# One order of steps for the whole encoder, forget gates in PSUM with c in SBUF, and decoder operations moved

## The chip, the cores and the metric

The kernel runs on one core of one Trainium2 chip. The metric is device time in microseconds (us) of one execution; the time before is the median of three runs, 1788.76 us (1788.23 to 1789.52). Engines: PE multiplies matrices, VectorE (DVE) and ScalarE (ACT) work on tiles of 128 partitions, GpSimd (POOL) gathers rows by DMA and computes powers, SyncE (SP) issues the other transfers.

## The reference

A small language model tower on tokens x of 16 sequences by 512 positions, in three parts, all in fp32. `gathered = emb[clip(x + offsets)]` takes nine neighbouring rows of a table per token, `einsum('btkh,ohk->bto', gathered, W) + b` makes 64 features of them. Then an encoder and decoder of LSTMs with 128 units on the normalized features:

```
z = xw + h @ U ;  i, f, g, o = split(z)
c = sigmoid(f) * c + sigmoid(i) * tanh(g) ;  h = sigmoid(o) * tanh(c)
```

A forward and a backward LSTM run over all 512 steps and give their last h. The decoder LSTM takes both as a constant input, runs 512 steps and gives `dec @ Wo + bo`, added to the features. Last, on the normalized sum, a mixture of six experts (three layers of 64), of which a router picks the best two per token with softmax weights; their sum is added.

## The kernel before, in words

Units lie on the partitions, so a step of one LSTM is a 128x16 tile per gate. The recurrent product is done in fp16 parts (hi and lo of the weights and of h): hi h against both weights, then lo h against hi. `recur` (L580) issues for each gate two products that need hi h and, last, one that needs low h; the forget gate's bank `z_f` is finished first, then the three others in `z_igo`. What does not depend on h (bias and x W) is put into the banks ahead by `seed_input` (L596), four steps at a time.

A step of one direction goes round the engines. ACT reads the forget gate (`gf`, L392), then i and g (`gi`, `gfc`), then o. DVE multiplies gate and old c into `gfc` (forget, L990), makes c by a scan over pairs (cell, L999). ACT takes tanh of c (L408). DVE makes h in fp16 (`hhi`, hidden, L1005), h in fp32 (L1007) and their difference (`hlo`, low, L1016). PE's next `recur` waits for hi and low. In the texts "f" and "b" behind an operation name the forward and backward direction; "hi f" is the fp16 h of the forward one.

The order on each engine is written out by hand, and each engine's queue is strictly in order; semaphores carry the dependences. Three stages:

- First half of the encoder, steps 0 to 255, in half-steps (`front`, `hide`, `pair` on DVE, L1028 to L1059; `pair` on PE, L661, and on ACT, L456): the two directions are half a step apart, and between PE's products of one direction and of the other stand seeds and a piece of the embedding. c, tanh and h are in SBUF (`own`). The embedding of a chunk of 128 tokens takes four steps; it runs some chunks ahead. PE transposes the gathered rows (L640, L643), ACT and DVE split them into fp16 parts `rT_hi` and `rT_lo` (L423 to L429, L899), PE multiplies 15 products with the convolution's weights, DVE adds the bias (hx, L914), makes mean and variance (L919, L923), GpSimd the reciprocal root (L333), DVE the normalized `xn32` (L936), ACT and DVE its parts `xn` (L437, L909), PE transposes them (L632) and ACT copies the result to `xT` (L441), which the seeds read. In the last eight steps ACT and DVE also split the decoder's weights (`dec_hi`, `dec_lo`).
- Second half, steps 256 to 511, in whole steps (`pair_apart`, L467, L685, L1061): PE does both directions' products one behind the other and then both seeds; DVE does forget and cell of f and of b, then hidden and low of f and of b. c, tanh and h lie in PSUM (`late`, in the banks pA and pB, free by then), the forget gate in SBUF.
- Decoder (`chunk`, L1110), 64 chunks of eight steps, with forget gate, c, tanh and h in PSUM and a copy of c in SBUF (`keep`, L1012) for the next forget. The experts' work of the two chunks before is spread over the steps s = 0 to 7 in front of hidden and behind low: y1 (L1123), its statistics (L1163, L1128), `ve` (L1179), GpSimd's root (L374), `fx` (L1131), PE's transposition of fx (L803) and the layers, `m8`, `dl`, GpSimd's power `ex` (L376), its sum `exs` (L1139), the reciprocal (L1182) and the routing.

Of the kernel before, what the change touches and what calls it, by code (L numbers as in the profile page):

```python
# [46 lines left out]
def tower(nc, ids, table, conv_w, conv_b, w_in, u_in, bias, bias_d, wd, ud, wo,  # L47
          r_w1, r_b1, r_w2, r_b2, e_w1, e_b1, e_w2, e_b2, e_w3, out):
    with ExitStack() as ctx:
# [100 lines left out]
        late = [cell_bank(x)[0:3] + (gf[d][:],) for d, x in enumerate((pA, pB))]  # L150
# [40 lines left out]
        e_t01 = sem("e_t01")  # L191
# [12 lines left out]
        s_late = sem("s_late")  # L204
# [3 lines left out]
        ai = [sem("ai_f"), sem("ai_b")]  # L208
# [202 lines left out]
        def _(act):  # L411
            act.wait_ge(dh[1], 1)


            nc.scalar.activation(tc[0][:], h32[1][:], ACT.Sigmoid).then_inc(ao[1], 1)
            def embed(h, r, q, t, n, x):

                c = r + SEED * q
                if t:
                    if h == 2:  # L420
                        act.wait_ge(e_t01, c + SEED)
                        act.wait_ge(e_conv, c + SEED * 5)
# [827 lines left out]
```

## Time and profile before

| | us |
|---|---|
| median of three runs | 1788.76 |
| the profiled execution, its own time | 1790.13 |
| its span, first to last instruction | 1788.3 |
| PE busy, share of the span | 1534.9, 86% |
| DVE busy | 1462.3, 82% |
| ACT busy | 1088.9, 61% |
| POOL busy | 257.0, 14% |

Matmuls are pipelined, so their bars overlap; on DVE and ACT a bar begins before the one ahead has ended, too. Times are from the span's start. The granted clock of PE reads 0.5, the lower of its two levels (1.2 GHz), in every slice of the page but the first; the DMA engines read one tenth busy in the first half and nothing after it.

### The profile page before, as it was taken

How to read it: one execution, taken by the hardware profiler on the slowest of the kernel's cores; microseconds unless marked ns; L12 is line 12 of the kernel's file. 1: busy time of each engine (PE TensorE's matmuls, PEld its weight loads, DVE VectorE, ACT ScalarE, POOL GpSimd, SP SyncE). 2: the span in 40 equal slices, each digit the busy share in tenths (PEclk: the TensorE clock that was granted, in tenths of full speed). 3: DMA queues.
4: the chain of work that ended last, by engine and by line, in shares of the span. 5: the costliest groups of instructions: out<-in, count | busy, mean ns of one | idle time of the engine just before them, and what ended most of it. 6: DMA issues, size and time to landing. Idle time of an engine off the chain costs nothing.

```text
span 1788.3 us, 78618 instructions
## 1 busy us (share of the span) xinstructions
PE 1534.9 (86%) x25216; PEld 1294.7 (72%) x25216; DVE 1462.3 (82%) x10524; ACT 1088.9 (61%) x8720; POOL 257.0 (14%) x337
## 2 busy tenths in 40 slices
PE   6999999999877777777768888888888888888887
PEld 5888888888666666666656777777777777777776
DVE  6999999999788888888877777777777777777776
ACT  5777777777666666666654555555555545555553
POOL 4222222222000000000001111111111111111111
PEclk7555555555555555555555555555555555555555
DMA  4111111111000000000000000000000000000000
GB/s 121 40 40 40 40 44 42 40 40 34 3 1 0 0 0 0 0 0 0 0 1 3 2 3 2 2 3 2 3 2 2 3 2 2 3 2 3 2 2 4
DMA packets 17738, 23.81 MB, mean 13 GB/s; under 512 B 12710, under 2 KB 12711, under 8 KB 17703
## 3 DMA queue, kind: packets, MB, share of 16 engines
q0 software_dynamic: 5120, 18.88, 3.7%
q1 hardware_dynamic: 12582, 4.50, 1.0%
q8 instruction: 18, 0.29, 0.1%
q14 instruction: 18, 0.14, 0.0%
HBM read 21.27 MB, written 2.10 MB: 13 GB/s over the span
## 4 chain that ended last, share of the span: by engine, by line
DVE 37%; issue 32%; PE 15%; POOL 9%; ACT 7%; DVEq 0%; POOLq 0%; DMA 0%; ACTq 0%
PE z_igo_f L571 7%; POOL ex L376 6%; DVE gfcf L990 5%; DVE hhif L1005 4%; PE z_f_f L571 3%; DVE pB L999 3%; DVE pA L999 3%; DVE gfcb L990 3%; DVE rT_lo L899 3%; DVE csb L999 3%; PE z_igo_b L571 3%; ACT gff L392 2%; ACT tcb L408 2%; DVE h32b L1007 2%; POOL rstd L374 2%
## 5 line engine op out<-in xcount | busy, mean ns | idle before, releaser
L571 PEld LDWEIGHTS z_igo_f<-hhif,hi 128*128 128x128 f16 x3072 | 225.6, 105 | 301.2 <-DVE hhif L1005 297.7
L571 PE MATMUL z_igo_f<-hhif,hi 128*128 128x16 f16 x3072 | 311.4, 182 | 135.4 <-DVE hhif L1005 125.4
L571 PE MATMUL z_igo_f<-hhif,lo 128*128 128x16 f16 x3072 | 288.3, 175 | 0.0
L392 ACT ACTIVATE z_f_b<-z_f_f 128x16 f32<-128x16 f32 x512 | 86.0, 168 | 247.9 <-PE z_f_f L571 246.1
L571 PE MATMUL z_igo_f<-hlof,hi 128*128 128x16 f16 x3072 | 233.8, 175 | 0.0
L571 PEld LDWEIGHTS z_igo_f<-hhif,lo 128*128 128x128 f16 x3072 | 231.7, 109 | 0.2
L990 DVE TENSOR_TENSOR gfcf<-z_f_b,csf 128x16 f32<-128x16 f32 x512 | 89.5, 175 | 147.4 <-ACT z_f_b L392 133.5
L403 ACT ACTIVATE gof<-z_igo_f 128x16 f32<-128x16 f32 x1024 | 196.6, 192 | 0.0
L571 PE MATMUL z_f_f<-hlof,hi 128*128 128x16 f16 x1024 | 195.1, 190 | 0.0
L394 ACT ACTIVATE gif<-z_igo_f 128x16 f32<-128x16 f32 x1024 | 189.6, 185 | 0.0
L395 ACT ACTIVATE gfcf<-z_igo_f 128x16 f32<-128x16 f32 x1024 | 184.5, 180 | 0.0
L571 PE MATMUL z_f_f<-hhif,lo 128*128 128x16 f16 x1024 | 178.6, 174 | 0.0
L571 PE MATMUL z_f_f<-hhif,hi 128*128 128x16 f16 x1024 | 178.6, 174 | 0.0
L571 PEld LDWEIGHTS z_igo_f<-hlof,hi 128*128 128x128 f16 x3072 | 171.1, 108 | 0.0
L376 POOL TENSOR_TENSOR ex<-ebase,dl 128x8 f32<-128x8 f32 x64 | 105.4, 1647 | 442.1 <-DVE dl L1136 442.1
L392 ACT ACTIVATE gff<-z_f_f 128x16 f32<-128x16 f32 x512 | 92.9, 181 | 114.0 <-PE z_f_f L571 113.9
L408 ACT ACTIVATE z_f_b<-z_f_b 128x16 f32<-128x16 f32 x512 | 86.0, 168 | 117.2 <-DVE z_f_b L999 116.9
L571 PE MATMUL z_igo_b<-hhib,hi 128*128 128x16 f16 x1536 | 153.3, 181 | 3.0
L571 PE MATMUL pB<-fxT,w 128*128 128x128 f32 x512 | 149.2, 448 | 4.1 <-ACT fxT L550 0.4
L571 PE MATMUL z_igo_b<-hhib,lo 128*128 128x16 f16 x1536 | 144.2, 175 | 0.0
L374 POOL TENSOR_TENSOR rstd<-ve,halfneg 128x1 f32<-128x1 f32 x64 | 34.9, 545 | 740.1 <-DVE ve L1179 740.1
L999 DVE TENSOR_TENSOR_SCAN z_f_b<-gif,gfcf 128x32 f32<-128x32 f32 x512 | 118.9, 232 | 17.6
(257 smaller groups left out, 6594.3 us busy)
## 6 DMA issues: line engine op xcount, KB each, us to landing
out_h<-yout SPq DMA_DIRECT2D x64, 32.0 KB
rows<-in_table,idx_c POOLq DMA_INDIRECT x58, 3.5
raw<-in_L_attn_Wd SPq DMA_DIRECT2D x2, 256.0 KB, 3.4
raw<-in_L_attn_Uf SPq DMA_DIRECT2D x1, 256.0 KB, 3.1
raw<-in_L_attn_Ub SPq DMA_DIRECT2D x1, 256.0 KB, 4.6
raw<-in_L_attn_Wf SPq DMA_DIRECT2D x2, 128.0 KB, 5.4
raw<-in_L_attn_Wb SPq DMA_DIRECT2D x2, 128.0 KB, 6.4
raw<-in_L_attn_Ud SPq DMA_DIRECT2D x1, 256.0 KB, 2.8
```

Of the source, the lines that this page charges most:

```text
L374: nc.gpsimd.tensor_tensor(rstd[:], ve[:], halfneg[:], ALU.pow).then_inc(f_rstd, 1)
L376: nc.gpsimd.tensor_tensor(ex[:], ebase[:], dl[:], ALU.pow).then_inc(f_ex, 1)
L392: a.activation(home[d][3], z_f[d][:, k * B:(k + 1) * B], ACT.Sigmoid, scale=1 / S).then_inc(af_, 1)
L394: a.activation(gi[d][:, :, 1], z[:, 0:B], ACT.Sigmoid, scale=1 / S)
L395: a.activation(gfc[d][:, :, 0], z[:, B:2 * B], ACT.Tanh, scale=1 / S).then_inc(ai_, 1)
L403: nc.scalar.activation(go[d][:], z[:, 2 * B:3 * B], ACT.Sigmoid, scale=1 / S).then_inc(ao_, 1)
L408: nc.scalar.activation(t_, c_[:, :, 1], ACT.Tanh).then_inc(at_, 1)
L571: return nc.tensor.matmul(o, l, r, start=start, stop=True, skip_group_check=True)
L899: v.scalar_tensor_tensor(out=rT_lo[0:rows_k, q, cols], in0=src, scalar=SX, in1=rT_hi[0:rows_k, q, cols], op0=ALU.mult, op1=ALU.subtract).t ...
L990: v.tensor_tensor(gfc[d][:, :, 1], home[d][3], (late if home is late else own)[d][0][:, :, 1], ALU.mult).then_inc(dp_, 1)
L999: v.tensor_tensor_scan(c_.rearrange("p b k -> p (b k)"), gi[d][:].rearrange("p b k -> p (b k)"), gfc[d][:].rearrange("p b k -> p (b k)"), ...
L1005: v.scalar_tensor_tensor(out=hhi[d][:, s, :], in0=go[d][:], scalar=HS, in1=t_, op0=ALU.mult, op1=ALU.mult).then_inc(dhi_, 1)
```

## The change

The half-step order goes, and all 512 encoder steps use one `pair` on each engine. On PE both products stand first, then the seeds, then one slot of the embedding with index r = 0 to 3; on ACT the slot stands behind the second tanh; on DVE a slot is spread over four places of the step. The 15 products of the convolution are cut 5 and 10 (r = 1 and 3). The xn transposition moves from pB to pA, and DVE's `rT_lo` of the last row block is cut into two halves. In the second half the forget gate goes to PSUM (`late = [cell_bank(pA), cell_bank(pB)]`), forget reads c from SBUF, and `keep` copies it there. In the decoder ve, fx, exs and the reciprocal change places.

```
-        late = [cell_bank(x)[0:3] + (gf[d][:],) for d, x in enumerate((pA, pB))]
+        late = [cell_bank(pA), cell_bank(pB)]
...
+def embed(r, i, q, t, n, x):
+    c = i + SEED * q
+    if r == 0 and t:
+        act.wait_ge(e_conv, c + SEED * 5)
         act.wait_ge(e_xnT, c + SEED * 4)
+        nc.scalar.activation(rT_hi[:, q, 0:2 * P], pA[:, 0:2 * P], ACT.Copy, scale=SX).then_inc(e_hi, SEED // 2)
+    if r == 1 and t:
+        act.wait_ge(e_c1, c + SEED)
+        nc.scalar.activation(rT_hi[:, q, 4 * P:5 * P], pB[:, 0:P], ACT.Copy, scale=SX).then_inc(e_hi4, SEED)
+    if r == 1 and x:
...
+        if t:
+            act.wait_ge(e_lo0, c + SEED)
+        else:
+            act.wait_ge(e_xnT, c + SEED * 4)
+        nc.scalar.activation(xT[:, bass.ds(col, P)], pA[:, 2 * P:2 * P + P // 2].bitcast(F16), ACT.Copy).then_inc(e_xT, SEED)
+    if r == 2 and t:
+        act.wait_ge(e_tr, c + SEED * 7)
+        nc.scalar.activation(rT_hi[:, q, 2 * P:4 * P], pA[:, 2 * P:4 * P], ACT.Copy, scale=SX).then_inc(e_hi, SEED // 2)
+    if r == 3 and n:
+        act.wait_ge(e_xn32, c + SEED * 5)
+        nc.scalar.activation(xn[:, 0:D], xn32[:], ACT.Copy).then_inc(e_xnhi, SEED)
+    if r == 1 and n:
...
+        act.wait_ge(e_hx, c + SEED * 5)
+        nc.scalar.activation(h1[:].rearrange("p c d -> p (c d)")[:, bass.ds(col, D)], hx[:], ACT.Copy).then_inc(e_h1, SEED)
...
+def pair(i, home, t, norm, x, prep=False):
...
+        act_step(0, s, home, zi[0], zf[0], af[0], dp[0], ao[0], n)
+        act_step(1, s, home, zi[1], zf[1], af[1], dp[1], None, n)
+        act_cell(0, home, at[0], dc[0], n)
         act_out(1, s, ao[1])
+        act_cell(1, home, at[1], dc[1], n)
+        embed(r, i, q, t, norm[q], x[q])
...
+def embed(r, i, q, t, c, x):
     j = i * 2 + q
+    if r == 0 and t:
+        pe.wait_ge(s_rows[q], i * 16 + 32)
+        pe.wait_ge(e_split, SEED * (j + 6))
+        for m in range(2):
+            nc.tensor.transpose(pA[:, m * P:(m + 1) * P], rows[:, q, m * P:(m + 1) * P], ident[:])
+    if r == 0 and x:
+        if c and not t:
+            pe.wait_ge(e_split, SEED * (j + 6))
+        pe.wait_ge(e_xT, SEED * (j + 3))
         pe.wait_ge(e_xn, SEED * (j + 4))
+        nc.tensor.transpose(pA[:, 2 * P:2 * P + P // 2].bitcast(F16), xn[:], ident16[:]).then_inc(e_xnT, SEED)
+    if r == 1 and c:
+        pe.wait_ge(e_hx, SEED * (j + 5))
+        if t:
             nc.tensor.transpose(pB[:, 0:P], rows[:, q, (NK - 1) * P:], ident[:]).then_inc(e_t4, SEED)
+        product(1 - q, slice(0, 5), pB[:, 2 * P:2 * P + D]).then_inc(e_c1, SEED)
+    if r == 2 and t:
+        pe.wait_ge(e_lo, SEED * (j + 1))
+        for m in range(2, 4):
             tr = nc.tensor.transpose(pA[:, m * P:(m + 1) * P], rows[:, q, m * P:(m + 1) * P], ident[:])
+        tr.then_inc(e_tr, SEED)
+    if r == 3 and c:
+        if t:
+            pe.wait_ge(e_r4, SEED * (j + 7))
+        product(1 - q, slice(5, len(PRODUCTS)), pB[:, 2 * P:2 * P + D]).then_inc(e_conv, SEED)
 def pair(i, t, c, x):
...
         recur(0, UF, s, zi[0], zf[0], dhi[0], dlo[0], n)
         recur(1, UB, s, zi[1], zf[1], dhi[1], dlo[1], n)
+        if s == SEED and x[0]:
+            pe.wait_ge(e_xT, SEED * (i * 2 + 4))
+        if r == SEED - 1:
+            pe.wait_ge(af[0], n)
+        seed_input(0, r, 1 - half, cols[0])
+        if r < SEED - 1:
+            seed_input(1, r, 1 - half, cols[1])
+        embed(r, i, half, t, c[half], x[half])
+        if r == SEED - 1:
+            pe.wait_ge(af[1], n)
+            seed_input(1, r, 1 - half, cols[1])
...
+def after_forget_f(r, i, q, t, n, x):
+    c = i + SEED * q
+    if r == 2 and n:
+        dve.wait_ge(e_mv, c + SEED * 5)
+        v.tensor_scalar(ve[:], mv[:, 1:2], EPS, None, ALU.add).then_inc(e_ve, SEED)
+def after_forget_b(r, i, q, t, n, x):
+    c = i + SEED * q
+    if r == 0 and n:
+        dve.wait_ge(e_conv, c + SEED * 5)
+        v.scalar_tensor_tensor(out=hx[:], in0=pB[:, 2 * P:2 * P + D], scalar=1 / (SX * SW), in1=convb[:],
+                               op0=ALU.mult, op1=ALU.add).then_inc(e_hx, SEED)
+    if r == 1 and n:
+        dve.wait_ge(e_hx, c + SEED * 5)
         v.bn_stats(st[:], hx[:]).then_inc(e_st, SEED)
+    if r == 2 and t:
+        dve.wait_ge(e_hi4, c + SEED * 7)
+        low_rows(q, slice(4 * P, 4 * P + D), pB[:, 0:D])
+    if r == 3 and n:
+        dve.wait_ge(e_rstd, c + SEED * 5)
+        v.tensor_scalar(xn32[:], hx[:], mv[:, 0:1], rstd[:], ALU.subtract, ALU.mult).then_inc(e_xn32, SEED)
+def before_low_b(r, i, q, t, n, x):
+    c = i + SEED * q
+    if r == 1 and n:
+        dve.wait_ge(e_st, c + SEED * 5)
         v.bn_aggr(mv[:], st[:]).then_inc(e_mv, SEED)
+    if r == 2 and t:
+        low_rows(q, slice(4 * P + D, 5 * P), pB[:, D:P], e_r4)
+    if r == 3 and n:
+        dve.wait_ge(e_xnhi, c + SEED * 5)
+        v.tensor_tensor(xn[:, D:2 * D], xn32[:], xn[:, 0:D], ALU.subtract).then_inc(e_xn, SEED)
+def after_low_b(r, i, q, t, n, x):
+    c = i + SEED * q
+    if r == 0 and t:
+        dve.wait_ge(e_hi, c + SEED * 6 + SEED // 2)
+        low_rows(q, slice(0, P), pA[:, 0:P], e_lo0)
+    if r == 1 and t:
+        dve.wait_ge(e_xT, c + SEED * 4)
+        low_rows(q, slice(P, 2 * P), pA[:, P:2 * P], e_lo)
+    if r == 2 and t:
+        dve.wait_ge(e_hi, c + SEED * 7)
+        low_rows(q, slice(2 * P, 3 * P), pA[:, 2 * P:3 * P])
+    if r == 3 and t:
+        low_rows(q, slice(3 * P, 4 * P), pA[:, 3 * P:4 * P], e_split)
...
+def pair(i, home, t, norm, x, prep=False):
     for s in range(STEPS):
         n = i + s + 1
+        q, r = divmod(s, SEED)
+        slot = (r, i, q, t, norm[q], x[q])
+        forget(0, home, af[0], dp[0], n)
+        after_forget_f(*slot)
+        cell(0, home, dp[0], None, dc[0], n)
+        forget(1, home, af[1], dp[1], n)
+        after_forget_b(*slot)
+        cell(1, home, dp[1], None, dc[1], n)
+        hidden(0, s, home, at[0], dhi[0], dh[0], n)
+        if home is late:
+            keep(0, late)
+        low(0, s, home, dh[0], dlo[0], n)
+        hidden(1, s, home, at[1], dhi[1], dh[1], n)
+        if home is late:
+            keep(1, late)
+        before_low_b(*slot)
+        low(1, s, home, dh[1], dlo[1], n)
+        after_low_b(*slot)
+        if prep:
+            dec_lo(2 * s)
+            dec_lo(2 * s + 1)
...
+        if second and s == 0:
+            dve.wait_ge(f_exs, i - 1)
+            v.reciprocal(exr[:], exs[:]).then_inc(f_route[2], 1)
         if first:
             if s == 0:
                 dve.wait_ge(f_proj, i)
             if s == 1:
                 wait_apart(f_st, i)
                 v.bn_aggr(mv[:], st[:]).then_inc(f_mv, 1)
-            if s == 2:
-                dve.wait_ge(f_rstd, i)
-                v.tensor_scalar(fx[:, 0:D], y1[:], mv[:, 0:1], rstd[:], ALU.subtract, ALU.mult).then_inc(f_fx, 1)
...
-            if s == 7:
-                dve.wait_ge(f_ex, i)
-                v.tensor_reduce(exs[:], ex[:], mybir.AxisListType.X, ALU.add).then_inc(f_exs, 1)
         if second:
             if s == 1:
                 route(i - 1, 6)
                 v.tensor_tensor(pd[:], p8[:, 1:2], p8[:, 0:1], ALU.subtract).then_inc(f_route[7], 1)
+        if first and s == 1:
+            dve.wait_ge(f_mv, i)
+            v.tensor_scalar(ve[:], mv[:, 1:2], EPS, None, ALU.add).then_inc(f_ve, 1)
+        if second:
...
         if first:
             if s == 1:
-                dve.wait_ge(f_mv, i)
-                v.tensor_scalar(ve[:], mv[:, 1:2], EPS, None, ALU.add).then_inc(f_ve, 1)
+                dve.wait_ge(f_rstd, i)
+                v.tensor_scalar(fx[:, 0:D], y1[:], mv[:, 0:1], rstd[:], ALU.subtract, ALU.mult).then_inc(f_fx, 1)
             if s == 7:
-                dve.wait_ge(f_exs, i)
-                v.reciprocal(exr[:], exs[:]).then_inc(f_route[2], 1)
+                dve.wait_ge(f_ex, i)
+                v.tensor_reduce(exs[:], ex[:], mybir.AxisListType.X, ALU.add).then_inc(f_exs, 1)
```

The first `embed` and `pair` are ACT's, the second PE's, the third `pair` DVE's; the last part is the decoder on DVE. Indents are cut.

## Rows read from the trace of the kernel before

**Rows 1.** Operations of line L990: engine, op, out<-in, count, duration ns min/median/max, first and last start.

```profile
L990 DVE TENSOR_TENSOR gfcf<-z_f_b,csf x512: 174/175/176, 926.0 to 1771.7; 128x16 f32<-128x16 f32 x171
L990 DVE TENSOR_TENSOR gfcf<-gff,csf x256: 166/170/177, 28.7 to 489.1; 128x16 f32<-128x16 f32 x128
...
L990 DVE TENSOR_TENSOR gfcf<-gff,pA x256: 171/172/174, 491.8 to 921.0; 128x16 f32<-128x16 f32 x128
```

**Rows 2.** Timeline, second half, DVE: start us, duration us, engine, line, op, out<-in.

```profile
701.10 0.23 DVE L999 TENSOR_TENSOR_SCAN pB<-gib,gfcb 128x32 f32<-128x32 f32 x1
701.24 0.16 DVE L1005 SCALAR_TENSOR_TENSOR hhif<-gof,pA 128x16 f16<-128x16 f32 x1
...
701.52 0.17 DVE L1016 TENSOR_TENSOR hlof<-pA,hhif 128x16 f16<-128x16 f32 x1
701.61 0.16 DVE L1005 SCALAR_TENSOR_TENSOR hhib<-gob,pB 128x16 f16<-128x16 f32 x1
...
701.89 0.17 DVE L1016 TENSOR_TENSOR hlob<-pB,hhib 128x16 f16<-128x16 f32 x1
...
702.57 0.17 DVE L990 TENSOR_TENSOR gfcb<-gfb,pB 128x16 f32<-128x16 f32 x1
702.78 0.23 DVE L999 TENSOR_TENSOR_SCAN pB<-gib,gfcb 128x32 f32<-128x32 f32 x1
```

**Rows 3.** Timeline, decoder, DVE, from one chunk.

```profile
1300.32 0.32 DVE L1131 TENSOR_SCALAR fx<-y,mv,rstd 128x64 f32<-128x64 f32 x1
1300.55 0.16 DVE L1146 CAST topf<-top 128x8 f32<-128x8 uint32 x1
...
1301.63 0.17 DVE L990 TENSOR_TENSOR gfcf<-z_f_b,csf 128x16 f32<-128x16 f32 x1 [0.54 <-ACT z_f_b L392]
...
1303.32 0.17 DVE L990 TENSOR_TENSOR gfcf<-z_f_b,csf 128x16 f32<-128x16 f32 x1
...
1304.09 0.17 DVE L1007 SCALAR_TENSOR_TENSOR z_f_b<-gof,z_f_b 128x16 f32<-128x16 f32 x1
1304.17 0.17 DVE L1012 COPY csf<-z_f_b 128x16 f32<-128x16 f32 x1
1304.29 0.17 DVE L1016 TENSOR_TENSOR hlof<-z_f_b,hhif 128x16 f16<-128x16 f32 x1
...
1308.22 0.18 DVE L990 TENSOR_TENSOR gfcf<-z_f_b,csf 128x16 f32<-128x16 f32 x1 [0.26 <-ACT z_f_b L392]
...
1308.90 0.16 DVE L1139 TENSOR_REDUCE exs<-ex 128x1 f32<-128x8 f32 x1
...
1309.93 0.17 DVE L990 TENSOR_TENSOR gfcf<-z_f_b,csf 128x16 f32<-128x16 f32 x1 [0.42 <-ACT z_f_b L392]
```

**Rows 4.** Timeline, decoder, DVE, step 1 of the next chunk.

```profile
1312.77 0.13 DVE L1179 TENSOR_SCALAR ve<-mv 128x1 f32<-128x1 f32 x1
```

**Rows 5.** Operations of line L392, the forget gates on ACT, columns as in rows 1.

```profile
L392 ACT ACTIVATE gff<-z_f_f x512: 162/183/184, 28.5 to 920.8; 128x16 f32<-128x16 f32 x171
...
L392 ACT ACTIVATE z_f_b<-z_f_f x512: 168/168/168, 925.8 to 1771.5; 128x16 f32<-128x16 f32 x171
```

**Rows 6.** Timeline, first half, DVE.

```profile
204.56 0.29 DVE L899 SCALAR_TENSOR_TENSOR rT_lo<-pA,rT_hi 128x128 f16<-128x128 f32 x1
204.79 0.18 DVE L1005 SCALAR_TENSOR_TENSOR hhif<-gof,tcf 128x16 f16<-128x16 f32 x1
```

**Rows 7.** Timeline, second half, PE.

```profile
700.82 0.24 PE L571 MATMUL z_igo_b<-xT,lo 128*128 x1
```

**Rows 8.** Timeline, first half, PE.

```profile
202.18 0.47 PE L643 MATMUL pA<-ident,rows 128*128 128x128 f32 x1
202.44 0.22 PE L571 MATMUL z_igo_b<-hhib,hi 128*128 128x16 f16 x1
```

**Rows 9.** Timeline, first half, ACT.

```profile
204.06 0.41 ACT L423 ACTIVATE rT_hi<-pA 128x256 f16<-128x256 f32 x1
```

**Rows 10.** Busy time of each engine in eight steps of the second half.

```profile
core 0: us, PE busy (x) PEld busy (x) DVE busy (x) ACT busy (x) POOL busy (x), PEclk, DMA share, GB/s
700.00:713.40 13.40, 10.52 (x244) 8.93 (x241) 11.19 (x82) 8.96 (x80) 0.00 (x0) 0.50 0.00 0
```

More of the change, by code:

```diff
@@ new lines, in low_rows @@
+            def low_rows(q, cols, src, done_=None):
+                piece = v.scalar_tensor_tensor(out=rT_lo[:, q, cols], in0=src, scalar=SX, in1=rT_hi[:, q, cols],
+                                               op0=ALU.mult, op1=ALU.subtract)
+                if done_ is not None:
+                    piece.then_inc(done_, SEED)
+            def after_forget_f(r, i, q, t, n, x):
[3 more added lines that the diff above has]
+                    v.tensor_scalar(ve[:], mv[:, 1:2], EPS, None, ALU.add).then_inc(e_ve, SEED)
@@ L1042, in _ @@
-            FULL = (True, True, (True, True))
-            NONE = (False, False, (False, False))
-            def hide(i, k):
-                s, d = divmod(k, 2)
-                hidden(d, s, own, at[d], dhi[d], dh[d], i + s + 1)
-            def pair(i, now, after):
-                for k in range(1, 2 * STEPS):
-                    hide(i, k)
-                    if k < 2 * STEPS - 1:
-                        front(i, k + 1, *now)
-                if after:
-                    front(i + STEPS, 0, *after)
-                    hide(i + STEPS, 0)
-                    front(i + STEPS, 1, *after)
@@ L1061, in pair_apart @@
-            def pair_apart(i):
+            def pair(i, home, t, norm, x, prep=False):
                 for s in range(STEPS):
                     n = i + s + 1
-                    for d in range(2):
-                        forget(d, late, af[d], dp[d], n)
-                        cell(d, late, dp[d], None, dc[d], n, T // 2)
-                    for d in range(2):
-                        hidden(d, s, late, at[d], dhi[d], dh[d], n)
-                        low(d, s, late, dh[d], dlo[d], n + d)
@@ L1072, in _ @@
-            front(0, 0, *FULL)
-            hide(0, 0)
-            front(0, 1, *FULL)
-            with dve.Fori(0, T // 2 - 4 * STEPS, STEPS) as i:
-                pair(i, FULL, FULL)
-            tail = [FULL, (False, True, (True, True)), (False, False, (True, False)), NONE + (True,), None]
-            for k in range(4):
-                pair(T // 2 - (4 - k) * STEPS, tail[k], tail[k + 1])
-            low(1, STEPS - 1, own, dh[1], dlo[1], T // 2 + 1)
-            dve.wait_ge(e_xT, SEED * NCH)
@@ L1082, in _ @@
-            for d in range(2):
-                dve.wait_ge(dc[d], T // 2)
-                v.tensor_copy(late[d][0], own[d][0]).then_inc(s_late, 1)
-            dve.wait_ge(s_late, 2)
+                    q, r = divmod(s, SEED)
+                    slot = (r, i, q, t, norm[q], x[q])
[4 more added lines that the diff above has]
+                    after_forget_b(*slot)
@@ L1086, in _ @@
             with dve.Fori(T // 2, T, STEPS) as i:
-                pair_apart(i)
+                pair(i, late, False, NO, NO)
             dve.wait_ge(e_h1, SEED * NCH)
```

238 lines of the change are left out of this document (47 added, 191 removed).

## The prediction, made blind

> **What bounds the kernel now.** I read the operation-by-line view of the forget multiply first, because it runs once per direction and step and so marks the stages [rows 1]. The first half of the encoder runs from 28.7 to 489.1 us, 255 step lengths of 1.805 us. The second half runs from 491.8 to 921.0, 1.683 us a step, and the decoder from 926.0 to 1771.7, 511 lengths of 1.655 us. Between the first two stands a gap of 2.7 us instead of one step. Nearly all of the time is thus 1024 steps, and what a part of the change is worth is what it takes off a step of its stage.
>
> Then I read the order of time on VectorE (DVE) inside one step of the second half [rows 2]. No engine is full there: DVE waits, and so do the others. What closes is a ring through DVE's own order: scan b at 701.10, hi f at 701.24 (0.14 on, as soon as the scan lets it go), low f at 701.52 (0.28), hi b at 701.61 (0.09, behind low f), low b at 701.89 (0.28), then PE and ScalarE, forget b at 702.57 (0.68), scan b at 702.78 (0.21). The sum is 1.68, the step. So an operation costs time only if it lies in this ring: one between scan b and the next scan b, or one that makes the next forget late. The forward direction has its own ring of nearly the same length, with forget f 0.68 after low f, at 702.20 in this step.
>
> The decoder has one direction. Its quiet steps are read from rows three steps apart: 1303.32 to 1308.22 is 3 x 1.633 [rows 3]. Two others in the same rows are longer: 1301.63 to 1303.32 is 1.69 and 1308.22 to 1309.93 is 1.71. Eight quiet steps are 13.07, the mean chunk is 8 x 1.655 = 13.24 [rows 1], so 0.17 us per chunk is lost in three steps (0.06, 0.08, and some 0.04 in the step of 1300.32).
>
> **Part 1, the decoder moves.** The 0.08: before hi f the queue holds the sum of ex, which starts at 1308.90 [rows 3] because it waits for GpSimd's power; hi f stands right behind it. After the change it comes behind low, and the reciprocal goes into the next step ahead of y1. There it has the time between scan and tanh, and costs nothing unless it pushes y1 past the tanh. The other two are fx being late. It runs at 1300.32, PE waits for it and then puts a transposition ahead of the next step's recurrence; the transposed copy is late in turn, and so are the first two expert products a step on. The change computes ve ahead of hidden in step 1 and fx at the end of step 1. Is rstd there in time? ve starts at 1312.77 today [rows 4]; moved ahead of hidden it starts some 0.67 earlier (it needs the bn_aggr of the same step, done by then), and ve to fx, with GpSimd's power between them, is 0.79 today (1300.32 plus the chunk of 13.24 less 1312.77). GpSimd's queue keeps its order, rstd ahead of the power for ex. So fx starts near 1312.89, holds DVE for 0.23 (the next operation began at 1300.55 [rows 3]) and lets go at 1313.12. The next forget is due at 1313.19: it fits by 0.07. I take all three losses away: 63 chunks x 0.17 = -10.7 us. Bounds: nothing gained in the two PE steps if fx comes too late (-5), and -11.
>
> **Part 2, the second half.** ScalarE writes its forget gate into PSUM instead of SBUF: 183 ns today, 168 in the decoder, which does just that [rows 5]. The forget multiply has one PSUM operand before (c) and one after (the gate): 172 ns now, 175 in the decoder [rows 1]. The ring has one such pair: 15 - 3 = 12 ns a step. New are two copies of c a step, 512 in all. Each stands between the fp32 h and low, where DVE waits anyhow for h to be written: in the decoder h runs from 1304.09 to 1304.26, the copy starts in between at 1304.17, and low follows h's end at 1304.29 [rows 3]. So they cost nothing; without that cover they would cost 2 x 0.08 in the ring. Sum: 256 x 0.012 = -3.1 us, bounds -5 and +10 (a quarter of the cost without cover). The gap of 2.7 between the halves becomes a common step: the copies of c into PSUM and the wait for the last transposed rows go, -0.9.
>
> **Part 3, the first half.** It goes from half-steps (1.805) to the order of the second half, with c, tanh and h in SBUF. Without embedding I take 1.69 a step, the ring of [rows 2] and 0.01 for SBUF places (hi f has a bar of 0.18 in [rows 6] against 0.16). Then the embedding, four steps to a unit, with the clock of [rows 2]. PE ends a step's seeds at 700.87 (the last starts at 700.82 [rows 7]) and is free until the recurrence that needs hi f of 701.24; transposes take 0.26 each (202.18 to 202.44 [rows 8]). The gather's two issues on GpSimd wait for PE's transposes of steps 1 and 2 as before, a unit ahead of their use, and no transfer is on the path.
> - Step 0: two transposes and the one of xn end near 701.65; ScalarE's copy of 256 columns takes 0.41 [rows 9], so the rT_lo piece can start near 702.1. It holds DVE for at most 0.23 (204.56 to 204.79 [rows 6]), so forget f, due at 702.20, starts between 702.27 and 702.36. The hx behind forget b adds some 0.03. I take 0.12. On ScalarE the next step's gates are queued behind the copy, due 0.2 ahead of forget f, near 702.0, which the copy clears with its issue, if not with its end.
> - Step 1: a transpose and five products, then three ScalarE copies in a row, the second of which releases the rT_lo piece near 702.1; step 0's lateness has moved the next forget out as well. Between 0 and 0.13; I take 0.05.
> - Step 2: as step 0 without xn, the piece at 702.05; 0.05, and 0.03 for the two half pieces.
> - Step 3: xn32 between forget b and scan b holds DVE for 0.23 (as fx does [rows 3]), where the gap of 0.21 has 0.12 to spare: 0.12. The piece behind low b waits for nothing and just fits.
> The last step of a loop pass has DVE's branch behind such a piece, 0.15 in eight steps. Sum of a unit: 0.12 + 0.05 + 0.08 + 0.12 + 0.07 = 0.44, so 1.80 if every piece adds up; but lateness of f and of b in one unit overlap (step 1 hides part of step 0's), which I put at a quarter: 1.69 + 0.08 = 1.77. With 232 such steps and 24 nearly free of embedding at 1.70 (the weight pieces of the last eight add some 1.5 us): -0.035 x 232 - 0.10 x 24 + 1.5 = -9.0 us. Ends: all of it hidden, 1.69, is -29; all four pieces exposed at their full 0.23, with 0.12 and 0.08, is 1.12 a unit, 1.97 a step, +42. I stay near the worked value, as each of its terms has its own row, but keep -19 to +8. The head gains an xn difference ahead of the first forget, at most 0.3 us.
>
> **Sum.** -10.7 - 3.1 - 0.9 - 9.0 + 0.3 = -23.4. The profiled execution took 1790.1 (span 1788.3 and 1.8 around it) and becomes 1766.7. It stands 1.4 above the median of 1788.8, so for a median I say 1765.4.
>
> **Rivals.**
> 1. The first half gains nothing, as waits for ScalarE's copies hold forget f back by as much as the half-steps lose now: the other terms alone, 1774, between 1770 and 1783. For it: the embedding pieces end within 0.1 of where forget f is due, in three steps of four. Chance 0.22.
> 2. Slower. In whole-step order DVE's rT_lo piece stands directly ahead of the next forget, and waits for a copy that waits for PE's transposes; half-steps have no such row of waits. If all four pieces are exposed the first half takes +42 and the kernel 1816; it decides from the 14.4 us that the other terms gain, lost in 232 steps: a step over 1.867, or 0.71 lost per unit. Against it: that needs each copy 0.15 later than worked out. Chance 0.08, and 1792 to 1816.
> 3. DVE becomes the bound of the second half. It is busy for 11.19 of 13.40 us in eight steps [rows 10], and 16 copies with bars of 0.17 [rows 3] add 2.72: 13.91, more than the stretch. If bars could not overlap the step would be 1.74, +14 us instead of -3, and the kernel 1783. Against it: bars do overlap, as h's lasts 0.17 and the copy starts 0.08 behind it [rows 3]. The Trainium skill (Perfetto Trace Analysis, Identifying the Most-Contended Engine) takes VectorE's occupancy as a fair measure of how close it is to its limit. By that rule this rival would be the forecast; the rows above speak against it. Chance 0.06.
> 4. The decoder moves only exchange one wait for another: fx at the end of step 1 holds the forget of step 2 if rstd is over 0.07 late, or the reciprocal pushes y1. With 0.1 lost per chunk the part gains 4 instead of 11: 1773. Chance 0.14.
>
> One place where rule and row differ in a term: both operands of the forget in SBUF take 170 ns, one in PSUM 172 or 175 [rows 1]. The Trainium skill (VectorE: DVE Perf Modes, the TRN2 errata) gives a PSUM source 62 cycles more than an SBUF source, some 65 ns as an estimate from that page. By it the swap of operands would cost 0 instead of 3 ns, and the sum would be 0.8 us lower.
>
> **How the numbers follow.** The forecast has 0.50, the rivals 0.22, 0.08, 0.06 and 0.14. A measurement of this kernel tells about 0.2% from no change, 3.6 us. The forecast, rivals 1 and 4 lie below 1785, rival 3 on its edge, rival 2 above: faster 0.87, same 0.04, slower 0.09. The forecast's own range is 1754 to 1774; with rivals 1, 3 and 4 taken in it reaches 1783, and leaves out rival 2 and some of the far low end.
>
> **What would show it.** In the profile after: the forget rows of the first half some 1.77 apart (1.69 in its last steps), with forget f waiting behind rT_lo by about 0.1; second-half steps of 1.67 with the copy of c between h and low and low 0.28 behind hi; decoder chunks of 13.07, all steps 1.63, PE's transposition of fx early in its step. I am wrong if the first half's step is over 1.81 or under 1.73, if low moves away from hi in the second half, or if a decoder step of 1.69 or more remains.

## The result, and the profile after

The changed kernel takes 1783.34 us (median of 7 runs, 1783.16 to 1784.54) against 1788.75 for the kernel before in the same session (7 runs): ratio 0.9969, 95% interval 0.9960 to 0.9978. It is faster, by 5.4 us or 0.3%. The prediction was 1765.4, range 1754 to 1783. The profiled execution took 1783.34, its span is 1781.5. The profiled execution of before stood 1.4 above its median, so the spans differ by 6.8 and the medians by 5.4.

First, from the page of the changed kernel, the busy time by engine.

```profile
PE 1554.7 (87%) x25216; PEld 1298.4 (73%) x25216; DVE 1492.3 (84%) x11091; ACT 1115.9 (63%) x8720; POOL 257.1 (14%) x337
```

No engine is full, as before. The forget multiply marks the stages again: its line in the changed kernel, with duration in ns (min/median/max) and first and last start, as in [rows 1].

```profile
L956 DVE TENSOR_TENSOR gfcf<-z_f_b,csf x512: 174/174/176, 929.9 to 1765.0; 128x16 f32<-128x16 f32 x171
L956 DVE TENSOR_TENSOR gfcf<-gff,csf x256: 161/166/179, 28.2 to 493.3; 128x16 f32<-128x16 f32 x128
...
L956 DVE TENSOR_TENSOR gfcf<-pA,csf x256: 174/175/176, 495.0 to 924.9; 128x16 f32<-128x16 f32 x128
```

Set against [rows 1], first to last start of each stage:

| us | before | after | change | predicted |
|---|---|---|---|---|
| first half, 255 steps | 460.4 | 465.1 | +4.7 | -9.0 (256 steps) |
| from the last of them to the second half | 2.7 | 1.7 | -1.0 | -0.9 |
| second half, 255 steps | 429.2 | 429.9 | +0.7 | -3.1 (256 steps) |
| decoder, 511 steps | 845.7 | 835.1 | -10.6 | -10.7 |

The head, up to the first forget, gave 0.5 and the end 0.1; the sum is the span's -6.8. The decoder and the gap came as worked out. The second half lost its gain, and the first half went the wrong way.

**Decoder.** The timeline of DVE at the turn of a chunk:

```profile
1308.57 0.17 DVE L982 TENSOR_TENSOR hlof<-z_f_b,hhif 128x16 f16<-128x16 f32 x1
1308.66 0.15 DVE L1124 TENSOR_REDUCE exs<-ex 128x1 f32<-128x8 f32 x1
1309.24 0.17 DVE L956 TENSOR_TENSOR gfcf<-z_f_b,csf 128x16 f32<-128x16 f32 x1 [0.42 <-ACT z_f_b L390]
...
1310.87 0.17 DVE L956 TENSOR_TENSOR gfcf<-z_f_b,csf 128x16 f32<-128x16 f32 x1
...
1312.22 0.32 DVE L1121 TENSOR_SCALAR fx<-y,mv,rstd 128x64 f32<-128x64 f32 x1
1312.50 0.17 DVE L956 TENSOR_TENSOR gfcf<-z_f_b,csf 128x16 f32<-128x16 f32 x1
```

The sum of ex stands behind low and fx ahead of the forget of step 2, as [rows 3] did not have them, and the forgets are 1.63 apart on both sides.

**Second half.** The steps are worked out as medians by place in a loop pass of eight steps, from one gate f on ScalarE to the next. Seven steps fell from 1.677 to 1.667 us, 10 ns for the 12 predicted. The eighth, with the branch of DVE's loop, rose from 1.727 to 1.826. DVE's timeline, a common step and one behind the branch:

```profile
708.81 0.17 DVE L982 TENSOR_TENSOR hlob<-pB,hhib 128x16 f16<-128x16 f32 x1
709.10 0.17 DVE L956 TENSOR_TENSOR gfcf<-pA,csf 128x16 f32<-128x16 f32 x1
...
710.48 0.17 DVE L982 TENSOR_TENSOR hlob<-pB,hhib 128x16 f16<-128x16 f32 x1
710.96 0.18 DVE L956 TENSOR_TENSOR gfcf<-pA,csf 128x16 f32<-128x16 f32 x1 [0.30 <-ACT pA L390]
```

From low b to forget f it is 0.29 us in a common step and 0.48 behind the branch. Busy time in eight steps, the branch step among them, columns as in [rows 10]:

```profile
700.48:713.97 13.49, 10.60 (x245) 9.01 (x244) 11.85 (x98) 8.86 (x80) 0.00 (x0) 0.50 0.00 0
```

DVE has 16 instructions more than in [rows 10], x98 for x82, and is busy for 11.85 us in place of 11.19. The stretch of [rows 10] is 0.07 short of a pass; in a whole pass of before, 13.47 us, DVE is busy for 11.26.

**First half.** A unit is the four steps of one chunk's embedding; a loop pass has two. From gate f to gate f its steps take 1.84 (1.99 in the first unit of a pass, behind the branch), 1.90, 1.73 and 1.78 us, medians by place. Without embedding a step takes 1.692, as taken. The prediction counts from forget f to forget f, which puts the same lateness into other steps: 1.98, 1.76, 1.68 and 1.84 in the first unit, 1.99, 1.73, 1.70 and 1.97 in the second, the last with the branch behind it. By that count a unit's loss is mostly step 0's, 0.30 us. Steps 0 and 1 of a unit behind a branch, in one window of the timeline (DVE, then ACT, then PE; step 0 begins with the gate at 203.88, step 1 with that at 205.87):

```profile
204.29 0.18 DVE L956 TENSOR_TENSOR gfcf<-gff,csf 128x16 f32<-128x16 f32 x1
204.51 0.23 DVE L965 TENSOR_TENSOR_SCAN csf<-gif,gfcf 128x32 f32<-128x32 f32 x1
204.65 0.15 DVE L956 TENSOR_TENSOR gfcb<-gfb,csb 128x16 f32<-128x16 f32 x1
204.72 0.23 DVE L874 SCALAR_TENSOR_TENSOR hx<-pB,convb 128x64 f32<-128x64 f32 x1
204.86 0.21 DVE L965 TENSOR_TENSOR_SCAN csb<-gib,gfcb 128x32 f32<-128x32 f32 x1
...
206.08 0.29 DVE L857 SCALAR_TENSOR_TENSOR rT_lo<-pA,rT_hi 128x128 f16<-128x128 f32 x1 [0.21 <-ACT rT_hi L418]
206.28 0.17 DVE L956 TENSOR_TENSOR gfcf<-gff,csf 128x16 f32<-128x16 f32 x1
...
203.88 0.18 ACT L390 ACTIVATE gff<-z_f_f 128x16 f32<-128x16 f32 x1 [0.25 <-PE z_f_f L557]
...
205.59 0.38 ACT L418 ACTIVATE rT_hi<-pA 128x256 f16<-128x256 f32 x1 [0.27 <-PE pA L627]
205.87 0.18 ACT L390 ACTIVATE gff<-z_f_f 128x16 f32<-128x16 f32 x1
...
207.07 0.22 ACT L406 ACTIVATE tcb<-csb 128x16 f32<-128x16 f32 x1
207.21 0.28 ACT L421 ACTIVATE rT_hi<-pB 128x128 f16<-128x128 f32 x1
207.46 0.28 ACT L428 ACTIVATE xT<-pA 128x128 f16 x1
207.63 0.25 ACT L438 ACTIVATE h<-hx 128x64 f32 x1
207.78 0.18 ACT L390 ACTIVATE gff<-z_f_f 128x16 f32<-128x16 f32 x1
...
204.71 0.68 PE L621 MATMUL pA<-ident,rows 128*128 128x128 f32 x2
205.18 0.31 PE L627 MATMUL pA<-ident,xn 128*128 128x128 f16 x1
```

Two holds stand in step 0. On ACT, rT_hi waits 0.27 us for PE's last transposition, and the gate of step 1 can start only 0.28 behind it. On DVE, the rT_lo piece then waits 0.21 more, and forget f comes 0.41 behind its gate; where nothing stands between, it comes 0.22 behind. In the second unit of a pass PE starts the transpositions earlier, 0.64 behind the gate for 0.82 (medians), and forget f is as late (0.42). In step 1 ACT works without a pause from tanh b to the next gate: 207.07, 207.21, 207.46, 207.63, 207.78.

### The profile page after: what moved, and what is told of

It is laid out like the page before. It is cut to its first block, busy times and chain, and to the rows that moved or that the text cites. A ratio compares the mean times of both kernels' runs of the same rounds, so it can differ in the third digit from the quotient of the medians.

```text
span 1781.5 us, 78988 instructions
## 1 busy us (share of the span) xinstructions
PE 1554.7 (87%) x25216; PEld 1298.4 (73%) x25216; DVE 1492.3 (84%) x11091; ACT 1115.9 (63%) x8720; POOL 257.1 (14%) x337
## 4 chain that ended last, share of the span: by engine, by line
PE 55%; DVE 29%; ACT 8%; issue 7%; DVEq 1%; DMA 0%; POOL 0%; ACTq 0%; POOLq 0%
PE z_igo_f L557 20%; PE z_igo_b L557 13%; PE z_f_f L557 9%; PE pB L557 8%; DVE gfcf L956 5%; DVE pB L965 3%; DVE pA L965 3%; DVE hhif L971 3%; DVE gfcb L956 3%; ACT pA L390 2%; PE pA L557 2%; DVE rT_lo L857 1%; ACT z_f_b L406 1%; ACT z_f_b L390 1%; DVE csf L965 1%
## 5 line engine op out<-in xcount | busy, mean ns | idle before, releaser
L557 PEld LDWEIGHTS z_igo_f<-hhif,hi 128*128 128x128 f16 x3072 | 218.6, 105 | 368.3 <-DVE hhif L971 354.4
L557 PE MATMUL z_f_f<-hlof,hi 128*128 128x16 f16 x1024 | 198.8, 194 | 0.0
L392 ACT ACTIVATE gif<-z_igo_f 128x16 f32<-128x16 f32 x1024 | 190.1, 186 | 0.0
L557 PE MATMUL z_igo_b<-hhib,hi 128*128 128x16 f16 x1536 | 143.7, 174 | 0.0
L557 PE MATMUL z_igo_b<-g,w 128*128 128x128 f32 x384 | 126.1, 467 | 0.0
```

Of the source, the lines that this page charges most:

```text
L392: a.activation(gi[d][:, :, 1], z[:, 0:B], ACT.Sigmoid, scale=1 / S)
L557: return nc.tensor.matmul(o, l, r, start=start, stop=True, skip_group_check=True)
```

## The experiments

Kernel n below is run n of the table. Stage lengths are first to last forget f, as above, and steps are counted from gate f to gate f. All ratios are to the kernel before, on the same chip.

| | us | ratio, 95% interval | first half | second half | decoder |
|---|---|---|---|---|---|
| 1 decoder only | 1778.87 | 0.9938 (0.9925, 0.9952) | 460.4 | 429.2 | 835.2 |
| 2 second half only | 1794.36 | 1.0025 (1.0015, 1.0035) | 460.2 | 433.8 | 845.6 |
| 3 both, old first half | 1782.81 | 0.9960 (0.9946, 0.9974) | 460.6 | 433.8 | 834.9 |
| 4 first half only | 1797.96 | 1.0045 (1.0032, 1.0059) | 465.3 | 432.1 | 846.2 |
| 5 as 3, five waits ahead | 1775.78 | 0.9924 (0.9911, 0.9938) | 460.2 | 426.9 | 834.6 |
| 6 changed, hx later | 1781.97 | 0.9958 (0.9945, 0.9972) | 463.8 | 430.0 | 835.0 |
| 7 changed, piece in halves | 1783.42 | 0.9968 (0.9955, 0.9980) | 465.0 | 429.9 | 835.0 |
| 8 6 and 7 | 1782.33 | 0.9960 (0.9946, 0.9973) | 464.0 | 430.0 | 835.0 |
| 9 as 8, h1 in step 3 | 1783.20 | 0.9958 (0.9944, 0.9971) | 464.4 | 430.0 | 836.0 |
| 10 as 3, second half written out | 1774.43 | 0.9909 (0.9894, 0.9924) | 460.6 | 425.2 | 835.0 |
| 11 as 9, both halves written out | 1778.73 | 0.9934 (0.9920, 0.9947) | 465.4 | 425.0 | 835.7 |
| 12 as 11, xn difference later | 1775.46 | 0.9914 (0.9901, 0.9928) | 462.1 | 425.0 | 834.9 |
| 13 as 12, xT first | 1773.46 | 0.9907 (0.9890, 0.9923) | 460.0 | 425.0 | 834.8 |
| 14 as 10, old first half written out | 1774.14 | 0.9910 (0.9893, 0.9927) | 459.7 | 425.1 | 835.4 |

**The parts alone (1 to 4).** Each is one part of the change's diff put on the kernel before, 3 is 1 and 2 together, 4 the new first half with the second half and decoder of before.

> The kernel before with the four moved decoder operations alone. Theory (the three late operations per chunk were the whole loss of the decoder, 0.17 us in each of 63 chunks): -10.6 us, 1778.1, every decoder step 1.634. Rival (part of the gain after came from the other stages, or the moves only shift a wait when the encoder is as before): -4 to -8 us, a step of 1.66 or more left.

Measured: 11.0 us below the kernel before, every decoder step 1.634. The decoder's step of the prediction is shown. This kernel's head is that of the kernel before, and its first forget also comes 0.5 us earlier (28.2 for 28.7), so the 0.5 of the head is not shown to be the change's.

> The kernel before with the second half of the encoder alone changed: gates in PSUM, c read from SBUF, the copy of c. Theory (a step falls from 1.676 to 1.667, but the step at DVE's loop branch rises from 1.728 to 1.826, so nothing is left; the gap between the halves falls by 0.8): 1788 to 1789, same. Rival (copies are on the path, or DVE is full): the common step is 1.68 or more and the kernel slower by 2 to 14 us. Rival (the longer branch step belongs to the new loop body of all engines, not to DVE's copies): the branch step stays near 1.73 here and the kernel gains 3 to 4 us.

Measured: 4.5 us slower. The common step is 1.667 as in the changed kernel, but the branch step is 1.954 (before 1.727, changed kernel 1.826). Neither side expected that. With the same operations of DVE in the same order, the changed kernel and this one have two branch costs.

> Everything of the change but the first half, which stays in half-steps. Theory (the whole-step first half costs 4.5 us more than the half-steps, and the three parts add): 1778, 5 us under the changed kernel. Rival (the first half's loss is made up elsewhere, as at the handover between the halves): 1781 to 1784.

Measured: 7.1 below, with the branch step again 1.954. The theory missed by the size of that step. The total lies where the rival put it, but not for its reason: the first half is as before.

> The first half of the change alone: second half with the gate in SBUF and c in PSUM as before, decoder as before. Theory: its steps are 1.83 with embedding and 1.69 without, +4 us, 1793. Rival (the loss comes only with the other parts): 1788 or less.

Measured: 8.1 slower for the 4 expected; the first half +4.9, and the second half +2.9, although it keeps the forget gate in SBUF and has no copies: its common step is 1.677 as before, its branch step 1.825. So the dearer branch is not made by the copies.

**Where the loop stands (5).** Ahead of DVE's loop of the second half in kernel 3:

```
+            for _ in range(5):
+                dve.wait_ge(s_ids, 16)
             with dve.Fori(T // 2, T, STEPS) as i:
```

> The kernel of the run with the old first half (second half and decoder changed), with five waits that have long been met put ahead of VectorE's loop of the second half, so that the loop's code stands three instructions later, where it stands in the kernel before. Nothing inside the loop changes. Theory (where the loop's code lies decides what its branch costs): the loop-branch step falls from 1.954 us to about 1.72 (the common 1.667 and the 0.05 of the kernel before), 32 passes by 0.23 are 7.5 us, and the run comes to some 14.5 us below the kernel before. Rival (the loop's own instructions, the copies and the waits beside them, make its branch dear): the step stays at 1.95 and the run at 7 us below the kernel before.

Measured: 13.6 below, the branch step 1.730, the others 1.667. Nothing in the loop differs from kernel 3. DVE's timeline around the branch, first kernel 3, then kernel 5, then kernel 10, where no branch is left:

```profile
708.81 0.17 DVE L1015 TENSOR_TENSOR hlob<-pB,hhib 128x16 f16<-128x16 f32 x1
709.42 0.17 DVE L989 TENSOR_TENSOR gfcf<-pA,csf 128x16 f32<-128x16 f32 x1 [0.43 <-ACT pA L391]
```

```profile
704.88 0.17 DVE L1015 TENSOR_TENSOR hlob<-pB,hhib 128x16 f16<-128x16 f32 x1
705.26 0.17 DVE L989 TENSOR_TENSOR gfcf<-pA,csf 128x16 f32<-128x16 f32 x1 [0.21 <-ACT pA L391]
```

```profile
704.27 0.17 DVE L1015 TENSOR_TENSOR hlob<-pB,hhib 128x16 f16<-128x16 f32 x1
704.56 0.18 DVE L989 TENSOR_TENSOR gfcf<-pA,csf 128x16 f32<-128x16 f32 x1
```

Low b to forget f is 0.61, 0.38 and 0.29 us for the same two operations. The view names ACT's gate as what ended the idle time, but in kernel 3 that gate started early:

```profile
708.90 0.17 ACT L391 ACTIVATE pA<-z_f_f 128x16 f32<-128x16 f32 x1 [0.45 <-PE z_f_f L570]
```

It ends at 709.07, 0.35 ahead of the forget. What DVE lacked was its own next instruction, and the trace's records of DVE's sequencer show it. Between the two operations stand the branch and one register instruction. From the branch's end to the register instruction it is 0.24 us in kernel 3 and 0.14 in kernel 5, from that one's end to the forget 0.18 and 0.05 (medians of 31 passes). From the branch's end to the forget it is 0.47 in kernels 2 and 3, 0.33 in the changed kernel and in kernel 4, 0.24 in kernel 5 and before the change.

**Written out (10, 14).** `for i in range(T // 2, T, STEPS)` instead of the loop on DVE; 14 does the same to the loop of the old first half.

> The kernel with the old first half, VectorE's loop of the second half written out: 256 steps in a row, no branch and no register in the waits. Theory (the branch step's excess is the fetch behind a taken branch): all eight steps take 1.667 us, the second half falls from 439.2 to about 427 us, and the run comes to some 19 us below the kernel before (the old-first-half kernel stood 7 below, the one with the five waits ahead of the loop 13.6). Rival (code that runs once is fetched no faster than a loop's head): steps stay uneven, the mean is above 1.69, and the run is no better than 10 below.

Measured: 16.1 below, all eight steps 1.667, the second half 425.2. The expected 19 had the excess of the branch steps too high: 32 x 0.287 is 9.2, not 12.

> The kernel with the old first half and the written-out second half, with VectorE's loop of the first half written out too. Theory (steps 0 and 4 of a pass of the old first half are alike at 1.747, steps 1 and 3 are 0.06 longer in all than steps 5 and 7): at most 0.065 in 28 passes, 1.8 us, so some 18 below the kernel before. Rival (registers in the waits cost beside the branch, as in the second half, where writing out gave 12): 4 us or more.

Measured: 16.3 below; the first half gave 0.9 us, within the theory's bound. The old first half has its branch nearly hidden.

**The first half's holds, one after the other (6 to 9, 11 to 13).** The edits:

```
6   hx: after_forget_b(r 0) -> before_low_b(r 0)
7   rT_lo piece 0: after_low_b(r 0) -> two halves, after_forget_f(r 1) and ahead of low f (r 1)
8   7, and hx -> after_low_b(r 0)
9   8, and ACT: h1 in r == 1 -> r == 3
11  9, and for i in range(...) for both loops of DVE's encoder
12  11, and xn difference: before_low_b(r 3) -> after_low_b(r 3); last piece in halves around low b
13  12, and ACT, r == 1: xT ahead of rT_hi out of pB
```

> The changed kernel with the hx product of step 0 moved from behind the forget product of b to the gap ahead of b's low. Theory (hx behind the forget product holds the scan of b back by 0.15 us): step 0 of a unit falls from 1.84 (1.99 with the loop branch) by about 0.10, 58 units by 0.10 are 5.8 us, so some 11 us below the kernel before against 5.4 for the change. Rival (TensorE's wait for hx in step 1, with its products behind it, is what ends last): step 1 grows by what step 0 gives back, and the run stays at 5 below.

> The changed kernel with the first rT_lo piece of a unit taken from the end of step 0 and put in two halves of 64 columns into step 1, behind the forget product of f and ahead of the low of f. Theory (the piece waits for ScalarE's rT_hi, whose input comes late, and holds the forget product of step 1): step 1 falls from 1.90 to about 1.76 (0.20 is gone, two halves of 141 ns in gaps of 115 cost 0.03 each), 58 units by 0.14 are 8 us, so some 13.5 us below the kernel before. Rival (the lateness only moves on: xT, the second piece and TensorE's transposes of step 2 come later): step 2 grows by 0.1 or more and the run is within 3 us of the changed kernel.

> Both moves in the changed kernel, with hx at the end of step 0, where the first piece had stood. Theory: the gains add up: a unit falls by 0.14 for hx (it then lies whole in a gap of 203 ns) and by 0.14 for the piece, 58 units by 0.28 are 16 us, so some 21 us below the kernel before, and a first half of about 451 us. Rival (hx so late makes TensorE's products of step 1 late, which hold f's matmuls of step 2): step 1 or 2 takes back 0.1, and the run is some 15 below.

> The kernel with both moves and, besides, ScalarE's copy of hx to h1 moved from step 1 of a unit to step 3. Theory (in step 1 ScalarE's own row, the tanh of b, then rT_hi, xT and h1 one behind the other, ends at 1.90 us and holds the next gate, so taking VectorE's piece away there gave nothing): without h1 the next gate starts at about 1.77, step 1 falls from 1.896 by 0.12, 58 units by 0.12 are 7 us, so about 14 us below the kernel before against 7 with both moves alone. Rival (VectorE's second piece, which waits for xT, is what holds the step after): steps 1 and 2 together fall by less than 0.04, and the run gains under 2.5 us.

> The kernel with both moves and h1 in step 3, VectorE's loops of both halves written out. Theory: the first half loses 0.15 us in each of 28 passes (4 us), the second half 0.16 in each of 32 (5 us), so 9 us below the same kernel with loops, some 23 below the kernel before. Rival (in the first half the branch is hidden behind the late hx chain, or registers never cost): under 6 us.

> The same written-out kernel with the xn difference of step 3 moved behind the low of b and the last rT_lo piece in two halves around that low. Theory (the difference waits for ScalarE's xn, which starts only behind the tanh of b, and holds the low of b back by 0.2 us, which TensorE, the gate of b and the scan of b carry into step 0): steps 3 and 0 fall by 0.06 to 0.1 each, 58 units by about 0.13 are 7 us, some 30 below the kernel before. Rival (the halves cost what the difference cost): within 2 us of the written-out kernel.

> The last kernel (written out, xn difference behind the low of b) with ScalarE's xT of step 1 put ahead of its rT_hi out of the other bank. Theory (the unit is one chain through bank pA: transposes, rT_hi, first piece, xT, second piece, transposes; with the holds of steps 0 and 1 gone, xT at the end of ScalarE's step makes the second piece late, and that holds the forget product of step 2 from 0.21 to 0.41): xT ends some 0.18 earlier, step 2 falls from 1.89 to about 1.73, 58 units by 0.15 are 8.7 us, so about 24 us below the kernel before. Rival (xT then waits for the first piece, or the later rT_hi out of pB holds TensorE's products of step 3): step 2 or 3 gives under 0.05 in all, and the run is within 3 us of the last one.

Steps 0 to 3 of the unit that has no branch in front (steps 4 to 7 of a pass), medians in us; without embedding the sum would be 6.77:

| | step 0 | step 1 | step 2 | step 3 | sum |
|---|---|---|---|---|---|
| changed | 1.839 | 1.892 | 1.728 | 1.781 | 7.24 |
| 6 | 1.815 | 1.878 | 1.702 | 1.799 | 7.19 |
| 7 | 1.839 | 1.874 | 1.742 | 1.781 | 7.24 |
| 8 | 1.810 | 1.896 | 1.704 | 1.786 | 7.20 |
| 9 | 1.810 | 1.782 | 1.820 | 1.822 | 7.23 |
| 11 | 1.809 | 1.699 | 1.859 | 1.824 | 7.19 |
| 12 | 1.765 | 1.720 | 1.888 | 1.829 | 7.20 |
| 13 | 1.765 | 1.803 | 1.724 | 1.819 | 7.11 |

The first unit of a pass, which has the branch in front, is longer: 7.41 in the changed kernel, then 7.40, 7.42, 7.41, 7.38, 7.37, 7.33 and 7.33.

Nearly every theory lost its number: kernels 6 to 9 and 11 to 13 were expected 11, 13.5, 21, 14, 23, 30 and 24 us below the kernel before, and came 7.4, 6.0, 7.1, 7.4, 11.8, 15.1 and 17.0 below. hx gave 0.02 to 0.03 of 0.10, as ACT's rT_hi still holds the gate of step 1. The piece gave 0.02 in step 1 and lost 0.01 in step 2, as ACT's row of four still ends step 1. With h1 out of that row step 1 fell by 0.11, as theory 9 said, and step 2 took 0.12 back, as its rival said. Here is why, in ACT's and DVE's timeline of kernel 9:

```profile
206.34 0.22 ACT L406 ACTIVATE tcb<-csb 128x16 f32<-128x16 f32 x1
206.61 0.28 ACT L421 ACTIVATE rT_hi<-pB 128x128 f16<-128x128 f32 x1
206.91 0.28 ACT L428 ACTIVATE xT<-pA 128x128 f16 x1
207.08 0.18 ACT L390 ACTIVATE gff<-z_f_f 128x16 f32<-128x16 f32 x1
...
206.94 0.18 DVE L987 TENSOR_TENSOR hlob<-h32b,hhib 128x16 f16<-128x16 f32 x1
207.28 0.29 DVE L857 SCALAR_TENSOR_TENSOR rT_lo<-pA,rT_hi 128x128 f16<-128x128 f32 x1 [0.17 <-ACT xT L428]
207.49 0.17 DVE L961 TENSOR_TENSOR gfcf<-gff,csf 128x16 f32<-128x16 f32 x1
```

The gate comes earlier, but the second rT_lo piece waits for xT and stands ahead of the forget: 0.41 behind the gate again in this unit, the first of a pass, and 0.35 in the median of the second. Kernel 13 meant to shorten that link. Half of its rival came:

```profile
205.26 0.28 ACT L425 ACTIVATE xT<-pA 128x128 f16 x1 [0.35 <-DVE rT_lo L857]
205.44 0.27 ACT L428 ACTIVATE rT_hi<-pB 128x128 f16<-128x128 f32 x1
205.59 0.19 ACT L390 ACTIVATE gff<-z_f_f 128x16 f32<-128x16 f32 x1
```

xT now waits for the first piece, and the copy out of pB behind it holds the gate: step 2 fell by 0.16, as the theory said, and step 1 rose by 0.08. Of the xn difference's 0.13 step 0 gave 0.04, and in the second unit of a pass steps 1 and 2 took it back; most of the 3.3 us that kernel 12 gains in the first half comes from the first unit. The decoder of kernel 9 is 1.0 longer than that of 8 with nothing changed in it, which stays unexplained.

Writing the loops out gave the second half its 5.0 us and the first half nothing (464.4 to 465.4). The first unit of a pass stays 0.17 longer than the second with no branch on DVE (7.37 and 7.19). Gate f and PE's transpositions of kernel 11, first unit, then second:

```profile
262.66 0.18 ACT L390 ACTIVATE gff<-z_f_f 128x16 f32<-128x16 f32 x1
263.44 0.68 PE L621 MATMUL pA<-ident,rows 128*128 128x128 f32 x2
...
270.03 0.18 ACT L390 ACTIVATE gff<-z_f_f 128x16 f32<-128x16 f32 x1
270.66 0.67 PE L621 MATMUL pA<-ident,rows 128*128 128x128 f32 x2
```

PE starts them 0.78 behind the gate in the first unit and 0.63 in the second (medians 0.78 and 0.64), and rT_hi waits for them; DVE's branch is hidden behind that. PE's own loop still has its branch in front of the first unit. Whether that makes PE late was not tried.

So the embedding is one chain through bank pA (transposes, rT_hi, first piece, xT, second piece, transposes, rT_hi, pieces), cut into links by ACT's and DVE's fixed orders; moving one operation shifts the hold to the next link. In the second unit of a pass eight arrangements lie between 7.11 and 7.24. That the chain needs another bank, or xT a place between the gates, to get near 6.77 is argued; neither was tried.

**Versions.** Kernels 1, 5 and 10 to 14 beat both the kernel before and the changed one. The best three, 13, 10 and 14 (0.9907, 0.9909, 0.9910), cannot be told apart, and 12 (0.9914) not from them: with the loops written out, the repaired new first half (460.0) is level with the old one (459.7).

## Why the prediction was right and wrong

- **Decoder moves:** right, -10.6 for -10.7, alone too (-10.5 in the stage, -11.0 in all). The margin of 0.07 us for fx held.
- **Second half, the ring:** right. 10 ns a step for 12, with copies that cost nothing: the common step is 1.667 with them.
- **Second half, what was not in the sum:** the branch of DVE's loop. I treated the eight steps as alike, while 1.677 and 1.727 stood in the trace of before. The edit moved the loop's code, its branch step grew by 0.10, and 32 x 0.10 = 3.2 us is most of the 3.8 between -3.1 and +0.7. Rival 3 gave a loss in this stage another cause, DVE full, and that cause is excluded: 16 copies more raised DVE's busy time in a pass by 0.6 us (11.26 to 11.85), not by 2.72, since the bars overlap. The Trainium skill (Perfetto Trace Analysis, Identifying the Most-Contended Engine) takes VectorE's occupancy as a fair measure of how close it is to its limit. Here occupancy rose from 84 to 88% and the common step got shorter: the row decides.
- **Gap and head:** the gap gave -1.0 for -0.9. The head was put at +0.3 and came out at -0.5, but kernel 1 has the same -0.5 with the old head; the term cannot be read.
- **First half:** wrong, +4.7 for -9.0. The base, 1.69, was right. A unit lost 0.56 us where I had 0.44 and took a quarter off: 232 steps x (0.56 - 0.33) / 4 = 13.3 us, nearly all of the miss. Two steps failed. The first is the term of step 0, "forget f, due at 702.20, starts between 702.27 and 702.36", with hx 0.12. From forget f to forget f, as that term is meant, it came to 0.30; steps 1 and 2 behind it were 0.04 and 0.01 for 0.05 and 0.08, and step 3, where no branch follows, 0.15 for 0.12. The second is "lateness of f and of b in one unit overlap (step 1 hides part of step 0's), which I put at a quarter": the 0.56 is what is left after any overlap, and is more than the sum with nothing taken off.
- **What held step 0:** two holds, one on top of the other. The piece waits for rT_hi, which waits for PE, and forget f comes 0.41 behind its gate for 0.22: that is 0.2 for the 0.07 to 0.16 allowed. And I priced ACT's copies only as what releases a DVE piece, with the gate behind them, "which the copy clears with its issue": the gate itself comes 0.28 behind rT_hi's start, late by 0.15 in the second unit of a pass, and in step 1 ACT's row runs up to the next gate with no pause. Kernels 7 and 9 show that hold: without the piece step 1 stays at 1.87, with h1 out of the row it falls to 1.78.
- **The branch in the first half:** the unit behind it is 0.17 longer than the other (7.41 and 7.24), for the 0.15 of the sum. The size came out, but kernel 11 does not bear out the reason: with DVE's loop written out the difference is the same, and PE's transpositions are what is late there. So far as the runs show, this term was luck.
- **Rivals:** rival 1's mechanism (waits for ACT's copies hold forget f) happened, at more than its size: 1783.3 is just above its 1783. Rival 2's row of waits, from transposition through copy and piece to forget, is the one seen behind step 0. It asked for 0.71 a unit to turn the sign; it got 0.56. Its +42 takes 1.97 in all 256 steps; with the 232 and 24 of the sum it is +37. Rival 4 did not come.
- **The PSUM operand:** the forget with its gate in PSUM takes 175 ns, with both operands in SBUF 166 in the same run. The Trainium skill (VectorE: DVE Perf Modes, the TRN2 errata) gives a PSUM source 62 cycles more, some 65 ns by an estimate from that page. The measured difference is 9.

## What to carry to other kernels

Read the steps of a loop pass by their place before pricing an edit: an edit that only shifts code can change what the branch costs in every pass, and a part judged alone is judged with that cost in it. When work is spread over slots of a step, price each engine's own row up to its next critical instruction as a hold, not only the waits between engines; and take holds that depend on each other as a sum, not as overlapping. If a hold is removed and the time stays, look for the next link that ends at the same moment before giving up the theory.

## What the hardware showed that I had not expected

One loop of eight steps on VectorE costs 0.06 us a pass beyond common steps where its code stands in kernel 5, 0.16 in the changed kernel and 0.29 in kernel 3, with the same operations; five waits that had long been met, ahead of the loop, moved it from 0.29 to 0.06. Written out it costs nothing: 1.667 in all places.

That the time goes into fetching the code behind a taken branch is argued. The Trainium skill (Runtime: NRT & Kernel Launch, Instruction fetch mechanics) says that a taken branch breaks the sequential prefetch, that a target outside the window has to be fetched by DMA first, and gives that as one reason why kernels prefer to be unrolled. The last agrees with kernel 10. The DMA fetch does not fit: the instruction queue that grows when DVE's code is written out has 17 packets in kernel 3 and 40 in kernel 10, so in kernel 3 a loop of 32 passes fetches no packet a pass. The rows, kernel 3 first, then kernel 10:

```profile
q14 instruction: 17, 0.14, 0.0%
```

```profile
q14 instruction: 40, 0.33, 0.1%
```

The excess is there without such a fetch, and what in the code's place decides it stays open.
